# DLRM tower in fp32 on one core: layer 3 with the activations stationary, its result as a column of sample pairs

## Chip, cores and metric

The kernel runs on 1 core of one Trainium2 chip. The metric is the device time of one execution in microseconds (us); lower is better. A time "before" is the median of three executions on the chip.

## What is computed

For 2048 samples, 26 embedding rows of 128 numbers are gathered and put behind a dense row of 128. All pairs of the 27 rows are multiplied (a Gram matrix of each sample, its upper triangle of 351 numbers kept), and a small MLP follows. The change touches only the last line.

```python
e = jnp.stack([tbl_0[ids[:, 0]], ..., tbl_25[ids[:, 25]]], axis=1)
combined = jnp.concatenate([dense[:, None, :], e], axis=1)      # (2048, 27, 128)
interactions = jnp.einsum('bfd,bgd->bfg', combined, combined)   # upper triangle: 351
h = jnp.concatenate([dense, interactions_flat, dense], axis=1)  # (2048, 607)
h = jnp.maximum(h @ W_top1 + b_top1, 0.0)                       # 512
h = jnp.maximum(h @ W_top2 + b_top2, 0.0)                       # 256
y = h @ W_top3                                                  # (2048, 1)
```

## The kernel before

The batch is cut into 8 blocks of 256 samples (`BLOCKS`, `BLOCK`), each of two tiles of 128. Every engine has its own hand-written instruction stream, and semaphores tie the streams together; no scheduler moves anything. What each stream does for block n:

- **GpSimd (POOL)** gathers 17 of the 26 embedding rows of each sample by indirect DMA, one DMA a tile and table (line 369), into one of three row buffers. It waits only until TensorE has transposed the tile that used the buffer before.
- **VectorE (DVE)** builds the one-hot masks by which TensorE selects rows of the nine small tables (line 600, a ring of 24 masks), moves some transposes into X (line 561), takes the low part of a split, and folds the Gram results into rows of pairs with 26 short 32x32 transposes (line 632, in the last block line 646, twice 26 of half the width). The folds of a block start when its last Gram product is done.
- **ScalarE (ACT)** moves the selected rows (line 441) and transposes (line 377) into X, rounds to fp32r (lines 455, 464, 470), makes h2, layer 2's result with bias and ReLU (line 478), and copies layer 3's result out of PSUM (`y_out`, line 485).
- **TensorE (PE)** selects (lines 733 and 734, fp32r), transposes (lines 755 and 781), makes the Gram products (line 770: fp32, 32 stationary and 26 moving columns, four at a time in four 32-column strips of the array), and runs layers 1 and 2 (line 787) and layer 3 (line 821) of the block before, n - 1, in between. The last block's layers 1 and 2 stand at lines 835 and 851. The profile shows a pair of instructions for each matmul: PEld (LDWEIGHTS, the load of the stationary operand) and PE (MATMUL). A plain fp32 matmul, as at lines 770 and 821, is two such pairs.
- **SyncE (SP)** loads the dense rows, the ids and the weights, and stores y (lines 346 and 348). Before a store it waits for ScalarE's copy.

Layer 3 stands in TensorE's stream at one place of a block: behind the last transposes of tile 2n + 1 and ahead of the selections of block n + 1. h2 lies in SBUF as 128 partitions (a hidden unit of one half) x 2 halves x 256 samples. In the old form a column of the weight W_top3 is the stationary operand, with one column, and 256 samples are the moving operand:

```python
for k in range(M2):
    pe.wait_ge(s_h2, M2 * n + k + 1)
    last = nc.tensor.matmul(ps[0:1, M3_BANK, 0:BLOCK], w3_sb[:, k:k + 1],
                            h2[:, k, :], start=k == 0, stop=k == M2 - 1)
```

The result is one row of 256 numbers on one partition of PSUM bank 2, which ScalarE copies to SBUF. Behind this copy ScalarE makes `dense_T_hi` (line 455), VectorE makes `dense_T_lo` of that (line 564), and in the last block TensorE (`last_dense`) and VectorE's folds stand behind it.

Of the kernel before, what the change touches and what calls it, by code (L numbers as in the profile page):

```python
# [4 lines left out]
P = 128  # L5
# [4 lines left out]
TILE = 128  # L10
BLOCK = 2 * TILE
TILES = BATCH // TILE
BLOCKS = BATCH // BLOCK
PAIR_ROWS = FEATS * (FEATS - 1) // 2
HID1, HID2 = 512, 256
M1, M2 = HID1 // P, HID2 // P
# [62 lines left out]
M3_BANK = 2  # L79
# [13 lines left out]
def dlrm_kernel(nc, dense, ids, ids_kept, tables, w1, b1, w2, b2, w3, identity, pick, shifts, out):  # L93
# [5 lines left out]
    ids_v = ids.rearrange("(t p) f -> p t f", p=TILE)  # L99
    ids_pairs_v = ids_kept.rearrange("(k c) -> k c", c=2 * BLOCK)  # L100
    ids_lists_v = ids_kept.rearrange("(i c) -> i c", c=BLOCK)
    out_v = out.rearrange("(n b) o -> n o b", b=BLOCK)

    ctx = ExitStack()
    with ctx:
        room = [16512]

        def at(name, shape, dt, offset):
            return nc.alloc_sbuf_tensor_at(name, shape, dt, offset=offset)

        def sb(name, shape, dt=fp32):
            size = 4
            for n in shape[1:]:
                size *= n
            offset = room[0]
            room[0] += -(-size // 32) * 32
            return at(name, shape, dt, offset)

        def sem(name):
            return ctx.enter_context(nc.semaphore(name))  # L120
# [11 lines left out]
        w3_sb = sb("w3_sb", [P, M2])  # L132
        b2_sb = sb("b2_sb", [P, M2])
        y_at = room[0]
        y = sb("y", [1, 2, BLOCK])

        early = room[0]
        pairs_T_hi = sb("pairs_T_hi", [P, NK, BLOCK], f32r)
# [5 lines left out]
        h2 = sb("h2", [P, M2, BLOCK])  # L144
# [41 lines left out]
        ps = ctx.enter_context(nc.psum_tensor("ps", [P, 8, 512], fp32))  # L186
# [19 lines left out]
        s_out = [sem(f"s_out{b}") for b in range(2)]  # L206
# [29 lines left out]
        s_h2 = sem("s_h2")  # L236
        s_m3 = sem("s_m3")
        s_y = sem("s_y")
# [9 lines left out]
        def first_pair(n):  # L248

            return (n * NS + 6) // 2 if n else PE_PAIRS  # L250
# [5 lines left out]
        def tile_groups(t, g):  # L256
            return t * NG + g + 1
# [29 lines left out]
        @block.sync  # L287
        def _(sp):
            def load_dense(t):
                sp.dma_start(rows[:, t % SLOTS, 0, :], dense_v[t]).then_inc(s_dense[t % SLOTS], 16)  # L290

            def load_ids(k):
                sp.dma_start(ids_i[0:ROWS_P, k % ID_BUFS, :],
                             ids_pairs_v[k:k + 1, :].broadcast_to([ROWS_P, 2 * BLOCK])).then_inc(s_ids[k % ID_BUFS], 16)

            def more_ids(k0, k1):
                for k in range(k0 + ID_BUFS, min(k1 + ID_BUFS, PAIRS)):
                    sp.wait_ge(s_idp, k - ID_BUFS + 1 - PE_PAIRS)
                    load_ids(k)

            def load_raw(i):
                f = KEPT[i]
                table = tables[f].rearrange("(p c) d -> p c d", c=CHUNKS[f])
                for p0, p1 in RAW_PARTS:
                    sp.dma_start(raw[i][p0:p1], table[p0:p1]).then_inc(s_raw[i], 16)

            sp.dma_start(idx[:, 0, :], ids_v[:, 0]).then_inc(s_idx0, 16)
            sp.dma_start(pick_raw[:, :, :], pick).then_inc(s_pick, 16)
            sp.wait_ge(s_ones, 1)
            sp.dma_start(first_i[1:, :], ids_lists_v[0:FIRST]).then_inc(s_first, 16)  # L310
            load_raw(0)
            sp.dma_start(shift[:, :], shifts).then_inc(s_shift, 16)
            sp.dma_start(idx[:, 1:, :], ids_v[:, 1:]).then_inc(s_idx, 16)
            load_raw(1)
            load_dense(0)
            sp.dma_start(ident[:, :], identity).then_inc(s_ident, 16)
            for i in range(2, NS):
                load_raw(i)
            sp.wait_ge(s_pick_r, 1)
            load_dense(1)  # L320
            for k in range(PE_PAIRS, PE_PAIRS + ID_BUFS):
                load_ids(k)
            sp.dma_start(w3_sb[:, :], w3).then_inc(s_bias, 16)
            sp.dma_start(b2_sb[:, :], b2).then_inc(s_bias, 16)
            sp.wait_ge(s_lo, EARLY_RAWS)
            sp.dma_start(w1d[:, 0, :], w1[0:P, :]).then_inc(s_w1d, 16)
            sp.dma_start(w1d[:, 1, :], w1[P + PAIR_ROWS:, :]).then_inc(s_w1d, 16)
            for k, (_, n, row) in enumerate(K1):
                sp.dma_start(w1p[0:n, k, :], w1[P + row:P + row + n, :]).then_inc(s_w, 16)
            sp.dma_start(w1p[BIAS_ROW:BIAS_ROW + 1, NK - 1, :], b1).then_inc(s_w, 16)  # L330
            sp.dma_start(w2_raw[:, :, :], w2.rearrange("(m p) n -> p m n", p=P)).then_inc(s_w2, 16)
            sp.wait_ge(s_idp_pe, PE_PAIRS)
            load_dense(2)
            for n in range(BLOCKS):
                pair0, pair1 = first_pair(n), first_pair(n + 1)
                more_ids(pair0, pair0 + 2)
                for t in (2 * n, 2 * n + 1):
                    if t + SLOTS < TILES:
                        sp.wait_ge(s_tr, tile_groups(t, 0))
                        load_dense(t + SLOTS)  # L340
                    if t % 2 == 0:
                        more_ids(pair0 + 2, pair1 - 1)
                more_ids(max(pair0 + 2, pair1 - 1), pair1)
                if n >= 1:
                    sp.wait_ge(s_y, n)
                    sp.dma_start(out_v[n - 1], y[:, (n - 1) % 2]).then_inc(s_out[(n - 1) % 2], 16)
            sp.wait_ge(s_y, BLOCKS)
            sp.dma_start(out_v[BLOCKS - 1], y[:, (BLOCKS - 1) % 2]).then_inc(s_out[(BLOCKS - 1) % 2], 16)
            for b in range(2):
                sp.wait_ge(s_out[b], 16 * (BLOCKS // 2))  # L350
# [24 lines left out]
        def _(act):  # L375
# [47 lines left out]
            def split_weights():  # L423
                act.wait_ge(s_lo, NS)
                act.wait_ge(s_w_sum, 1)
                nc.scalar.copy(w1s_hi[:, :], w1d[:, 0]).then_inc(s_w_hi, 1)
                act.wait_ge(s_w, 16 * (NK + 1))
                for k, (_, n, _) in enumerate(K1):
                    n += k == NK - 1
                    nc.scalar.copy(w1p_hi[0:n, k], w1p[0:n, k]).then_inc(s_w_hi, 1)  # L430
                act.wait_ge(s_w2, 16)
                nc.scalar.copy(w2_hi[:, :, :], w2_raw[:, :, :]).then_inc(s_w_hi, 1)
# [24 lines left out]
            def pairs_T_out(n):  # L457
                for k, (_, rows_k, _) in enumerate(K1):
                    act.wait_ge(s_pt, NK * n + k + 1)
                    if n == 0 and k == 0:  # L460
                        act.wait_ge(s_fixed, 3)
                    if n >= 1 and k == 0:
                        act.wait_ge(s_m1, M1 * n)
                    nc.scalar.copy(pairs_T_hi[0:rows_k, k], ps[0:rows_k, PT_BANKS[k], 0:BLOCK]).then_inc(s_pt_hi, 1)
# [16 lines left out]
            def y_out(n):  # L481
                act.wait_ge(s_m3, n + 1)
                if n >= 2:
                    act.wait_ge(s_out[n % 2], 16 * (n // 2))
                nc.scalar.copy(y[:, n % 2], ps[0:1, M3_BANK, 0:BLOCK]).then_inc(s_y, 1)

            act.wait_ge(s_pick, 16)
            nc.scalar.copy(pick_r[:, :, :], pick_raw[:, :, :]).then_inc(s_pick_r, 1)
# [65 lines left out]
            for m in range(M2):  # L554
                h2_out(BLOCKS - 1, m)
            y_out(BLOCKS - 1)

        @block.vector
# [141 lines left out]
        def _(pe):  # L700
# [115 lines left out]
                    last.then_inc(s_m2, 1)  # L816

            def layer3(n):
                for k in range(M2):
                    pe.wait_ge(s_h2, M2 * n + k + 1)  # L820
                    last = nc.tensor.matmul(ps[0:1, M3_BANK, 0:BLOCK], w3_sb[:, k:k + 1],  # L821
                                            h2[:, k, :], start=k == 0, stop=k == M2 - 1)
                last.then_inc(s_m3, 1)
# [25 lines left out]
            def last_layer2(n):  # L849
                def product(m, k, w, x, start=False, stop=False):  # L850
                    return nc.tensor.matmul(ps[:, M2_BANKS[m], 0:BLOCK], w[:, k, m * P:(m + 1) * P], x[:, k],  # L851
                                            start=start, stop=stop)

                for k in range(M1):
                    pe.wait_ge(s_h1_hi, M1 * n + k + 1)
                    for m in range(M2):
                        product(m, k, w2_hi, h1_hi, start=k == 0)
                        product(m, k, w2_lo, h1_hi)
                pe.wait_ge(s_h1_lo, M1 * (n + 1))
                for m in range(M2):  # L860
                    for k in range(M1):
                        last = product(m, k, w2_hi, h1_lo, stop=k == M1 - 1)
                    last.then_inc(s_m2, 1)
# [5 lines left out]
            for n in range(BLOCKS):  # L869
                t = 2 * n  # L870
# [69 lines left out]
            last = BLOCKS - 1  # L940
# [1 line left out]
            pair_transposes(last)  # L942
            last_layer1(last)
            last_layer2(last)
            layer3(last)


_TABLES = [f"tbl_{i}" for i in range(FEATS - 1)]
# [37 lines left out]
```

## Time and profile before

| | us |
|---|---|
| median of 3 executions | 378.59 |
| lowest, highest | 378.52, 380.7 |
| the profiled execution, its own time | 376.43 |
| its span (first to last instruction) | 374.6 |
| TensorE busy in the span | 342.4 (91%) |
| VectorE busy | 302.3 (81%) |
| GpSimd busy | 262.6 (70%) |
| ScalarE busy | 177.5 (47%) |

The span is what the profile's rows add up to; 1.83 us of the profiled execution lie around it. Times of rows are counted from the start of the span. Busy time counts work alone, no waits for semaphores. TensorE's busy time is a union of overlapping spans, since matmuls are pipelined: the length of one MATMUL is a latency, and what it costs is the distance from one start to the next.

### The profile page before, as it was taken

To read this page: it belongs to the slowest core of one execution; us is meant where nothing else is said; L and a number is where in the kernel's file an instruction comes from. 1 tells how busy PE (TensorE), PEld (TensorE's weight loads), DVE (VectorE), ACT (ScalarE), POOL (GpSimd) and SP (SyncE) were. 2 spreads that over 40 slices of the span, in tenths; PEclk is the share of its full clock that TensorE was granted. 3 is DMA by queue.
4 is the path that set the end of the run, shared out by engine and by line. 5 is a ranking of instruction groups with operands and counts; after the bars stand their busy time and mean duration, and the time that the engine had idled before them with its cause. 6 is when DMAs were issued, how large, how long until landed. Compare 5 with 4: busy or idle time off the path is not lost.

```text
span 374.6 us, 14497 instructions
## 1 busy us (share of the span) xinstructions
PE 342.4 (91%) x6276; PEld 310.2 (83%) x6276; DVE 302.3 (81%) x935; ACT 177.5 (47%) x293; POOL 262.6 (70%) x276
## 2 busy tenths in 40 slices
PE   2788759999989999999999999999999999999967
PEld 1777548998789978999789977899789987899756
DVE  1899867997889959998799959799599968995281
ACT  5599681444434542544544542354523543354403
POOL 5787777777777777777777777777777777777100
PEclk9999979999999999999999999899999999999999
DMA  7997633243332443243332433133342333212000
GB/s 166 259 254 203 183 101 80 55 114 85 87 82 59 103 99 84 55 108 90 81 91 59 105 95 87 53 90 90 85 109 55 87 85 83 55 53 55 18 4 0
DMA packets 20391, 34.74 MB, mean 93 GB/s; under 512 B 7651, under 2 KB 10357, under 8 KB 20328
## 3 DMA queue, kind: packets, MB, share of 16 engines
q0 software_dynamic: 8704, 17.84, 21.2%
q1 hardware_dynamic: 11624, 15.98, 14.5%
q8 instruction: 49, 0.80, 0.9%
q14 instruction: 14, 0.11, 0.1%
HBM read 33.79 MB, written 0.01 MB: 90 GB/s over the span
## 4 chain that ended last, share of the span: by engine, by line
PE 74%; POOL 10%; DVE 7%; issue 5%; ACT 2%; DMA 2%; ACTq 0%; POOLq 0%
PE ps L787 17%; PE ps L733 16%; PE ps L734 15%; PE ps L770 12%; POOL rows L369 10%; PE ps L755 8%; DVE pairs L632 5%; PE ps L821 2%; PE ps L781 2%; DVE pairs L646 2%; DMA rows<-in_tbl,idx 1%; PE ps L835 1%; ACT X L377 1%; PE ps L851 1%; ACT ps L381 1%
## 5 line engine op out<-in xcount | busy, mean ns | idle before, releaser
L369 POOL DMA_INDIRECT rows<-in_tbl,idx x272 | 262.4, 965 | 84.8 <-issue 80.1
L600 DVE TENSOR_SCALAR onehot<-ps 125x256 fp32r<-125x256 f32 x590 | 200.9, 418 | 0.3
L733 PE MATMUL ps<-onehot,table_hi 125*128 125x256 f32 x608 | 158.7, 297 | 6.7 <-DVE onehot L600 4.0
L734 PE MATMUL ps<-onehot,table_lo 125*128 125x256 f32 x608 | 152.2, 287 | 0.0
L733 PEld LDWEIGHTS ps<-onehot,table_hi 125*128 125x128 f32 x608 | 118.1, 194 | 14.1 <-issue 12.0
L734 PEld LDWEIGHTS ps<-onehot,table_lo 125*128 125x128 f32 x608 | 118.4, 195 | 0.0
L441 ACT COPY X<-ps 128x256 f32<-128x256 f32 x72 | 48.5, 697 | 96.5 <-PE ps L734 65.8
L561 DVE COPY X<-ps 128x512 f32<-128x512 f32 x28 | 33.5, 1195 | 39.1 <-PE ps L755 39.1
L770 PE MATMUL ps<-X 128*32 128x26 f32 x4096 | 58.1, 195 | 6.9 <-issue 4.5
L770 PEld LDWEIGHTS ps<-X 128*32 128x32 f32 x4096 | 45.8, 111 | 22.4 <-issue 12.6
L377 ACT COPY X<-ps 128x384 f32<-128x384 f32 (+1 forms) x52 | 54.4, 1054 | 14.2 <-PE ps L755 13.2
L755 PE MATMUL ps<-ident,rows 128*128 128x128 f32 x288 | 45.7, 281 | 6.2 <-ACT X L377 4.9
L755 PEld LDWEIGHTS ps<-ident,rows 128*128 128x128 f32 x288 | 32.4, 142 | 8.2 <-issue 5.6
L632 DVE STREAM_TRANSPOSE pairs<-ps 128x64 f32<-128x64 f32 x182 | 27.4, 222 | 7.9 <-PE ps L770 7.6
L381 ACT ACTIVATE ps<-ids_i,shift 125x512 f32<-125x512 int32 (+1 forms) x37 | 23.0, 632 | 14.4 <-DVE onehot L600 14.4
L787 PE MATMUL ps<-pairs_T_hi,w1p_hi 123*128 123x256 f32 (+1 forms) x84 | 23.8, 283 | 0.0
L787 PE MATMUL ps<-pairs_T_lo,w1p_hi 123*128 123x256 f32 (+1 forms) x84 | 23.6, 281 | 0.0
L787 PE MATMUL ps<-pairs_T_hi,w1p_lo 123*128 123x256 f32 (+1 forms) x84 | 23.6, 281 | 0.0
L470 ACT ACTIVATE h_hi<-ps 128x256 fp32r<-128x256 f32 x32 | 12.4, 387 | 21.9 <-PE ps L787 18.5
L478 ACT ACTIVATE h<-ps,b_sb 128x256 f32<-128x256 f32 x16 | 7.6, 475 | 27.3 <-PE ps L787 25.0
L787 PE MATMUL ps<-h_hi,w_hi 128*128 128x256 f32 x56 | 19.2, 344 | 0.0
L564 DVE TENSOR_TENSOR table_lo<-raw,table_hi 125x1024 fp32r<-125x1024 f32 (+1 forms) x9 | 11.6, 1288 | 7.8 <-ACT table_hi L421 7.8
(60 smaller groups left out, 295.4 us busy)
## 6 DMA issues: line engine op xcount, KB each, us to landing
ids_i<-in_ids_kept SPq DMA_DIRECT2D x31, 250.0 KB
rows<-in_tbl,idx POOLq DMA_INDIRECT x272
raw<-in_tbl SPq DMA_DIRECT2D x7, 448.0 KB
raw<-in_tbl SPq DMA_DIRECT2D x2, 560.0 KB
rows<-in_dense SPq DMA_DIRECT2D x16, 64.0 KB
w1d<-in_w SPq DMA_DIRECT2D x2, 256.0 KB, 10.9
w_raw<-in_w SPq DMA_DIRECT2D x1, 512.0 KB, 13.6
w1p<-in_w SPq DMA_DIRECT2D x2, 246.0 KB
```

Source lines behind the costliest of these rows:

```text
L369: nc.gpsimd.indirect_dma_start(out=rows[:, t % SLOTS, GATHERED.index(col), :], out_offset=None, in_=tables[col - 1], in_offset=bass.Indire ...
L377: return nc.scalar.copy(dst, src)
L381: return nc.scalar.activation(dst, src, func, bias=shift[0:ROWS_P, at_c:at_c + 1])
L441: nc.scalar.copy(X[:, :, 1 + KEPT[j]], selected(j)).then_inc(s_sel_out, 1)
L561: return nc.vector.tensor_copy(dst, src)
L600: nc.vector.tensor_scalar(onehot[0:ROWS_P, q % RING, :], ps[0:ROWS_P, ID_BANKS[i // 2 % 2], half], float(c), None, ALU.is_equal).then_inc( ...
L632: nc.vector.transpose(pairs[:, :, a:a + 32], src).then_inc(s_fold, 1)
L733: nc.tensor.matmul(selected(j), table_hi[0:ROWS_P, AT[f] + c, :], hot, start=c == 0, stop=False)
L734: nc.tensor.matmul(selected(j), table_lo[0:ROWS_P, AT[f] + c, :], hot, start=False, stop=c == last_c).then_inc(s_used, 1)
L755: last = nc.tensor.transpose(ps[:, TR_BANKS[t % 2][g], j * TILE:(j + 1) * TILE], rows[:, t % SLOTS, GATHERED.index(col), :], ident[:, :])
L770: last = nc.tensor.matmul(ps[32 * s:32 * s + 32, GRAM_BANKS[u], j * COLS:(j + 1) * COLS], X_flat[:, a:a + 32], X[:, b, 0:COLS], start=True ...
L787: last = nc.tensor.matmul(dst, w, x, start=s, stop=e)
```

## The change

For the first seven blocks layer 3 has h2 as the stationary operand, 128 samples at a time, and one column of the weight as the moving operand. The 128 samples are every second one of the block (`t::2`), so that partition p of the result holds samples 2p and 2p + 1 in two columns. ScalarE copies 128 x 2 numbers in place of 1 x 256, and SyncE stores them as 128 pieces of 8 bytes in place of one piece of 1 KB. The wait on h2 is one for both halves. The last block keeps the old form under the name `last_layer3`. Nothing changes its place in any stream.

```diff
+    out_cols_v = out.rearrange("(n p t) o -> n p (t o)", t=2, p=TILE)
...
+        y_cols = sb("y_cols", [P, 2, 2])
...
                 if n >= 1:
                     sp.wait_ge(s_y, n)
-                    sp.dma_start(out_v[n - 1], y[:, (n - 1) % 2]).then_inc(s_out[(n - 1) % 2], 16)
+                    sp.dma_start(out_cols_v[n - 1], y_cols[:, (n - 1) % 2]).then_inc(s_out[(n - 1) % 2], 16)
...
-                nc.scalar.copy(y[:, n % 2], ps[0:1, M3_BANK, 0:BLOCK]).then_inc(s_y, 1)
+                if n < BLOCKS - 1:
+                    nc.scalar.copy(y_cols[:, n % 2], ps[:, M3_BANK, 0:2]).then_inc(s_y, 1)
+                else:
+                    nc.scalar.copy(y[:, n % 2], ps[0:1, M3_BANK, 0:BLOCK]).then_inc(s_y, 1)
...
             def layer3(n):
+                pe.wait_ge(s_h2, M2 * (n + 1))
+                for t in range(2):
+                    for k in range(M2):
+                        last = nc.tensor.matmul(ps[:, M3_BANK, t:t + 1], h2[:, k, t::2],
+                                                w3_sb[:, k:k + 1], start=k == 0, stop=k == M2 - 1)
+                last.then_inc(s_m3, 1)
+
+            def last_layer3(n):
                 for k in range(M2):
                     pe.wait_ge(s_h2, M2 * n + k + 1)
                     last = nc.tensor.matmul(ps[0:1, M3_BANK, 0:BLOCK], w3_sb[:, k:k + 1],
...
-            layer3(last)
+            last_layer3(last)
```

TensorE's stream at the end of block 1's transposes of tile 3, before. The shape is that of the output (partitions x columns); `rows` are gathered rows, `h_67` is h2, `w_sb` is the weight of layer 3:

```order
L770 MATMUL ps<-X 32x26 x16
L755 MATMUL ps<-ident,rows 128x128 x4
L770 MATMUL ps<-X 32x26 x16
L755 MATMUL ps<-ident,rows 128x128 x3
L821 MATMUL ps<-h_67,w_sb 1x256 x2
L733 MATMUL ps<-onehot,table_hi 128x256
L734 MATMUL ps<-onehot,table_lo 128x256
```

The same place after the change (`h_68` is h2; lines have moved by 6 or 7):

```order
L776 MATMUL ps<-X 32x26 x16
L761 MATMUL ps<-ident,rows 128x128 x4
L776 MATMUL ps<-X 32x26 x16
L761 MATMUL ps<-ident,rows 128x128 x3
L828 MATMUL ps<-w_sb,h_68 128x1 x4
L739 MATMUL ps<-onehot,table_hi 128x256
L740 MATMUL ps<-onehot,table_lo 128x256
```

Two matmuls with a 1 x 256 result became four with a 128 x 1 result, between the same neighbours.

ScalarE's stream around the copy of layer 3's result in block 1, before:

```order
L478 ACTIVATE h_67<-ps,b_sb 128x256 x2
L377 COPY X<-ps 128x4x128
L377 COPY X<-ps 128x3x128 x2
L381 ACTIVATE ps<-ids_i,shift 125x512
L485 COPY y<-ps 1x256
L455 CAST dense_T_hi<-X 128x256
```

And after the change:

```order
L481 ACTIVATE h_68<-ps,b_sb 128x256 x2
L380 COPY X<-ps 128x4x128
L380 COPY X<-ps 128x3x128 x2
L384 ACTIVATE ps<-ids_i,shift 125x512
L489 COPY y_cols<-ps 128x2
L458 CAST dense_T_hi<-X 128x256
```

Only the shape of the copy differs; `dense_T_hi` still stands right behind it.

## Rows read from the trace of the kernel before

**Rows 1.** The page: busy time of each engine, and the chain that ended last

```profile
PE 342.4 (91%) x6276; PEld 310.2 (83%) x6276; DVE 302.3 (81%) x935; ACT 177.5 (47%) x293; POOL 262.6 (70%) x276
PE 74%; POOL 10%; DVE 7%; issue 5%; ACT 2%; DMA 2%; ACTq 0%; POOLq 0%
```

**Rows 2.** Timeline, TensorE around layer 3: start us, length us, instruction, forms, count, idle before

```profile
97.28 0.55 PE L755 MATMUL ps<-ident,rows 128*128 128x128 f32 x3
97.76 1.02 PE L821 MATMUL ps<-h,w_sb 128*1 128x256 f32 x4
98.72 0.39 PE L733 MATMUL ps<-onehot,table_hi 125*128 125x256 f32 x1
98.94 0.28 PE L734 MATMUL ps<-onehot,table_lo 125*128 125x256 f32 x1
99.06 0.28 PE L733 MATMUL ps<-onehot,table_hi 125*128 125x256 f32 x1
```

**Rows 3.** Timeline, TensorE: transposes followed by fp32r matmuls

```profile
77.85 0.60 PE L755 MATMUL ps<-ident,rows 128*128 128x128 f32 x4
78.21 0.36 PE L787 MATMUL ps<-dense_T_hi,w1s_hi 128*128 128x256 f32 x1
78.41 0.28 PE L787 MATMUL ps<-dense_T_hi,w1s_lo 128*128 128x256 f32 x1
78.52 0.28 PE L787 MATMUL ps<-dense_T_lo,w1s_hi 128*128 128x256 f32 x1
```

**Rows 4.** By line and form, loads of stationary operands: duration ns min/median/max

```profile
L821 PEld LDWEIGHTS ps<-h,w_sb x32: 79/82/83, 97.8 to 372.1; 128*1 128x1 f32 x32
L770 PEld LDWEIGHTS ps<-X x4096: 105/110/158, 42.2 to 359.3; 128*32 128x32 f32 x196
L733 PEld LDWEIGHTS ps<-onehot,table_hi x608: 186/188/337, 10.5 to 343.0; 125*128 125x128 f32 x152
L755 PEld LDWEIGHTS ps<-ident,rows x288: 137/140/230, 24.2 to 353.3; 128*128 128x128 f32 x144
```

**Rows 5.** Timeline, a quarter of a Gram unit: its 32 matmuls and its 32 loads

```profile
101.39 0.45 PE L770 MATMUL ps<-X 128*32 128x26 f32 x32
101.39 0.35 PEld L770 LDWEIGHTS ps<-X 128*32 128x32 f32 x32
```

**Rows 6.** Timeline, two successive loads, of 128 and of 123 columns

```profile
97.28 0.20 PEld L755 LDWEIGHTS ps<-ident,rows 128*128 128x128 f32 x2
363.18 0.29 PEld L781 LDWEIGHTS ps<-ident,pairs 128*123 128x123 f32 x2 [2.93 <-DVE pairs L646]
```

**Rows 7.** VectorE's waits: us in total, times, longest

```profile
DVE pairs L632 <- PE ps L770: 7.6, 7, 2.0
```

**Rows 8.** Timeline, the shortest wait of VectorE before a block's folds

```profile
149.66 0.54 DVE L632 STREAM_TRANSPOSE pairs<-ps 128x64 f32<-128x64 f32 x3 [0.32 <-PE ps L770]
```

**Rows 9.** Timeline, GpSimd near the end of tile 9's gathers

```profile
218.07 0.94 POOL L369 DMA_INDIRECT rows<-in_tbl,idx  x1 [0.30 <-issue]
219.32 0.94 POOL L369 DMA_INDIRECT rows<-in_tbl,idx  x1 [0.30 <-issue]
220.56 0.94 POOL L369 DMA_INDIRECT rows<-in_tbl,idx  x1 [0.30 <-PE ps L755]
```

**Rows 10.** The chain in order of time: a gather's landing, and last transposes of tiles 5, 9, 15

```profile
49.06 4.82 DMA rows<-in_tbl,idx
...
140.06 0.48 PE ps L755 x3
...
224.14 0.48 PE ps L755 x3
...
353.24 0.48 PE ps L755 x3
```

**Rows 11.** Timeline of all engines, the last block behind layer 3

```profile
353.64 1.02 PE L821 MATMUL ps<-h,w_sb 128*1 128x256 f32 x4
353.75 0.92 ACT L377 COPY X<-ps 128x384 f32<-128x384 f32 x1 [1.00 <-PE ps L755]
354.71 0.36 ACT L485 COPY y<-ps 1x256 f32<-1x256 f32 x1
354.98 0.70 ACT L455 CAST dense_T_hi<-X 128x256 fp32r<-128x256 f32 x1
355.71 0.66 DVE L564 TENSOR_TENSOR dense_T_lo<-X,dense_T_hi 128x256 fp32r<-128x256 f32 x1 [1.64 <-ACT dense_T_hi L455]
```

**Rows 12.** Timeline and windows: a stall of TensorE, and the clock behind it

```profile
235.06 0.18 PE L770 MATMUL ps<-X 128*32 128x26 f32 x1 [1.45 <-issue]
235.50:238.90 3.40, 3.40 (x18) 3.40 (x17) 3.40 (x25) 1.18 (x3) 2.73 (x3) 0.50 0.24 63
```

**Rows 13.** SyncE's issues of DMAs, by line: 128 partitions, and y

```profile
L290 SPq DMA_DIRECT2D rows<-in_dense x16: 346/352/4432, 6.5 to 292.7; - x16
L346 SPq DMA_DIRECT2D out<-y x7: 238/239/316, 99.6 to 355.1; - x7
```

## The prediction

> **What bounds the kernel now.** I read the page first: TensorE is busy for 91% of the span and is 74% of the chain that ended last, VectorE is 81% busy and GpSimd 70% with 10% of the chain [rows 1]. The reader is to see that time taken from TensorE counts, unless VectorE or GpSimd is close behind. The timeline of TensorE around layer 3 comes next [rows 2], since a MATMUL's length there is a latency and only the distance between starts is a cost. Last I ask who would be late if TensorE were early: VectorE before its folds [rows 7, 8], GpSimd's gathers [rows 9, 10] and ScalarE's copy in the last block [rows 11].
>
> **What layer 3 costs before.** The three transposes end at 97.28 + 0.55 = 97.83, and each is 0.27 long (the two in rows 3 that overlap end so too), so the last starts at 97.56. From there to the second selection matmul at 98.94 are 1.38 us [rows 2]. Within it: 0.20 to the first layer 3 matmul, where one transpose by itself takes 0.11 (0.55 less 0.27 over two distances, less the first, exposed load); four matmuls of 0.213 each ((1.02 - 0.378) / 3, which is 512 passes at 2.4 GHz); and 0.22 between the first two selection matmuls in place of 0.12, since the first load of the selection is not hidden. Two changes of the array's shape, to one stationary column and back, cost some 0.09 each on top.
>
> Without layer 3 the same stretch would be as another place shows it [rows 3]: the last of four transposes starts at 77.85 + 0.60 - 0.27 = 78.18, the second fp32r matmul at 78.41, 0.23 us, with nothing exposed. So layer 3 costs 1.38 - 0.23 = 1.15 us a block.
>
> **What it costs after.** Four plain fp32 matmuls are eight pairs of a load and a MATMUL, by the two pairs of each in line 821 (four for its two matmuls). A MATMUL with one moving column is next to nothing, so the pace is that of eight loads of 128 stationary columns. The trace of before has no such load, and I bound it by its neighbours. A plain fp32 load takes 82 ns with one column and 110 with 32 [rows 4]: 28 ns for 31 columns, or 0.9 ns each, so one of 128 columns should take about 82 + 127 x 0.9 = 196. The fp32r load of 128 columns takes 188. Loads of that length run at a distance of 0.12 from start to start (98.94 to 99.06), where the matmul of 256 columns over them is hardly shorter. The Gram products say that plain fp32 loads and short MATMULs overlap and that their pace is the load's: (0.45 - 0.19) / 31 x 4 = 0.033 us for each set of four strips [rows 5], near the 0.028 of 32 columns and well under a load and 52 passes one after the other (0.028 + 0.022). So I take 0.118 for each pair.
>
> Then from the last transpose's start: 0.11 for it, 8 x 0.118 up to the first selection matmul, 0.118 to the second: 1.17 us. All shapes are 128 stationary columns, so no change of the array's shape is left, and the first load runs under the last transpose, as in rows 3. The saving is 1.38 - 1.17 = **0.21 us** a block. One wait for both halves of h2 adds nothing, as an earlier wait ahead of tile 2n + 1's transposes has covered both already.
>
> Both ends of the unknown. Cheapest: the load runs as fast as that of line 755's transposes, which also are fp32 with 128 columns and have two loads within 0.20 of which the second lasts 0.14, so 0.06 from start to start [rows 6]. Then 0.11 + 7 x 0.06 + 0.11 + 0.12 = 0.76, a saving of 0.62. Dearest: each load stands exposed behind its MATMUL, as the first of a selection does (0.22, rows 2). Then 0.11 + 8 x 0.22 + 0.12 = 1.99, a loss of 0.61. The stationary operand is read with a step of two numbers, which no row of before shows; these two ends hold for that as well. I stay at 0.118, since it is the row nearest in columns and in length, and the one that the slope of the plain fp32 loads meets.
>
> On the load I weigh a rule of the Trainium skill: "TensorE: Matmul & The Clock Gate", section LDWEIGHTS, gives columns / 1.2 ns, so 107 ns here; the trace agrees within 11 ns on fp32r, and by it the saving would be 0.30 a block. Its section on fast weight load gives that to loads of 128 columns that are not fp32. Here the trace stands against the page: an fp32 load of 128 columns, line 755's, has 0.06 where one of 123 columns has 0.29 - 0.19 = 0.10 [rows 6].
>
> **Does the saving pass on?** Behind layer 3 come selections and Gram products, and VectorE's folds wait for the last of these: 7 waits of 7.6 us in total [rows 7]. The shortest is 0.32 [rows 8], over 0.21, so VectorE hides nothing in the six blocks from 1 to 6 and folds start 0.21 sooner in each. 6 x 0.21 = 1.26 us. The gathers are the other rival for the bound: GpSimd issues one each 1.25 us without a pause (218.07, 219.32, 220.56), whatever TensorE does, and two tiles of 17 take 42.5 us, while TensorE takes (353.24 - 140.06) / 5 = 42.6 a block [rows 9, 10]: near each other, so the room matters. Tile 9's last gather begins at 219.32 and its last transposes at 224.14 [rows 9, 10]: 4.8 us, and only three layers 3 stand before it in the stream, 0.63 us at this price. A gather's landing in the chain took 4.82 us from its issue [rows 10], but that was while the weights were being loaded. So there is cover.
>
> In block 7 the work behind layer 3 is different [rows 11]: TensorE waits for ScalarE's copy of the last transposes (353.75 + 0.92 = 354.67) whatever layer 3 does. But ScalarE's y (354.71), then `dense_T_hi` (354.98), `dense_T_lo` and the folds are a chain to the end. Before, layer 3's result is there 0.20 + 3 x 0.213 + 0.38 = 1.22 after the last transpose's start. After, 0.11 + 7 x 0.118 + 0.17 = 1.10 (0.17 is what a MATMUL lasts beyond its columns, 0.38 - 0.21). So y starts 0.12 sooner, ahead of which ScalarE is free, as its next instruction can start some 0.2 before the copy ends. The copy of y holds the next instruction for 0.27 (354.71 to 354.98); 2 columns in place of 256 make this 0.05 to 0.27, and I take 0.14, the middle. 0.12 + 0.13 = 0.25 us.
>
> SyncE's issue goes from 0.24 us (y) to some 0.35, the price of a load of 128 partitions [rows 13]; SyncE waits most of its time, and a slot of y is needed again only two blocks later, so 0. The Trainium skill, "DMA: Bandwidth & Descriptors", section Specifications, puts line rate at 512 B and above, with a read-modify-write below; pieces of 8 bytes speak against this change, but nothing waits for the first six stores, and the seventh has 18 us until the end.
>
> **Sum.** 1.26 + 0.25 = 1.5 us. The profiled execution, at 376.43, would take 374.9. It lies 2.2 under the median of 378.59, and I take the 1.5 from the median: **377.1 us**, 0.4% less.
>
> **Rivals.**
> - *Fast loads.* The plain fp32 load of 128 columns is as quick as line 755's. 0.62 a block, but VectorE's wait caps it in at least one block at 0.32 [rows 8]; 5 x 0.62 + 0.32 + 0.3 = 3.7 us, so 374.9. For it: same type and column count. Against it: fp32r loads of 128 columns are slow, and line 755 is a transpose.
> - *Exposed loads (the other side).* Each MATMUL of one column has to be through before the next load starts, or a read with a step is slow. It decides above 1.38 - 0.23 = 1.15 us for eight pairs, so above 0.144 each; at 0.22, 0.61 lost in six blocks and about as much less 0.13 in the last: 4.1 us, so 382.7. Against it: the Gram products' pace [rows 5].
> - *Nothing passes on.* If VectorE or the gathers take over, the six blocks' saving is hidden and 0.25 is left: 378.3. Against it: rows 7 to 10.
> - *A stall elsewhere.* At 233.6 TensorE stood for 1.45 us for no cause in the profile, and then the granted clock was 0.50 for 3.4 us, 1.2 GHz [rows 12]. It cost 1.45 + 1.7 = 3.1 us. TensorE's stream gets 14 matmuls longer, so such a stall can fall elsewhere, go, or come twice: 377.1 - 3.1 = 374.0, or 380.2.
>
> **Chances.** Forecast 0.60, fast loads 0.13, exposed loads 0.06, nothing passes on 0.10, stall gone 0.05, stall twice 0.06. A difference within 1% (3.8 us) is about what a measurement of this kernel can't tell from no change. Faster by more than that, under 374.8: the stall gone, and half of the fast loads, 0.12. Slower, over 382.4: the exposed loads and a little of the rest, 0.07. Within: 0.81. The range goes from 374.6 (below fast loads) to 380.0 (nearly the doubled stall), leaving out the exposed loads and most of the case without the stall.
>
> **What would show it.** Right: eight loads of line 828 a block, each near 190 ns and 0.118 apart; about 1.17 us from the last transpose to the second selection matmul, and 0.12, not 0.22, between the first two selection matmuls; VectorE's waits before the folds shorter by 0.21, none at zero; ScalarE's copy of y under 0.3 in its hold on the next instruction. Wrong: loads 0.06 or 0.22 apart; a gap of 0.2 or 0.3 at either border of layer 3, by which the step between fp32 and fp32r would cost; TensorE waiting for gathers; or a stall with a clock of 0.50 at another place.

## The result, and the profile after

| | before | after |
|---|---|---|
| median of 22 executions, us | 378.59 | 382.94 |
| lowest, highest | 375.55, 384.58 | 378.46, 389.07 |
| ratio to before, 95% interval | | 1.010 (1.0079 to 1.0121) |
| span of the profiled execution | 374.6 | 380.9 |

The change makes the kernel 1.0% slower: 4.4 us between the medians, where 1.5 us less were forecast, and outside the range. The medians hold all 22 executions; the ratio leaves out the slow ones, over 1.5% above the fastest: five after, one before. A profiled execution is one draw; its span grew by 6.3 us.

First the place that was changed. The timeline of TensorE around layer 3 in block 1, after (start us, length us, instruction, forms, count):

```profile
97.34 0.55 PE L761 MATMUL ps<-ident,rows 128*128 128x128 f32 x3
97.73 1.00 PE L828 MATMUL ps<-w_sb,h 128*128 128x1 f32 x8
98.59 0.37 PE L739 MATMUL ps<-onehot,table_hi 125*128 125x256 f32 x1
98.79 0.28 PE L740 MATMUL ps<-onehot,table_lo 125*128 125x256 f32 x1
98.91 0.28 PE L739 MATMUL ps<-onehot,table_hi 125*128 125x256 f32 x1
```

The last transpose starts at 97.34 + 0.55 - 0.27 = 97.62, the second selection matmul at 98.79: 1.17 us, as forecast, against 1.38 before [rows 2]. The eight matmuls are (1.00 - 0.26) / 7 = 0.11 apart by this row, whose first start is early; over all seven blocks the median distance of two starts is 0.118. The gaps of 0.20 and 0.31 at the borders are gone. By line, the loads and ScalarE's copy (duration ns min/median/max):

```profile
L828 PEld LDWEIGHTS ps<-w_sb,h x56: 195/196/198, 97.6 to 357.5; 128*128 128x128 f32 x56
L489 ACT COPY y_cols<-ps x7: 161/161/174, 99.3 to 357.8; 128x2 f32<-128x2 f32 x7
```

The load takes 196 ns, what the slope from 1 to 32 columns gave [rows 4], with a step of two samples at no price. The copy takes 0.16 in place of 0.36, and in block 7 holds the next instruction for 0.06 in place of 0.27:

```profile
356.76 1.00 PE L828 MATMUL ps<-w_sb,h 128*128 128x1 f32 x8
356.96 0.93 ACT L380 COPY X<-ps 128x384 f32<-128x384 f32 x1 [1.00 <-PE ps L761]
357.80 0.16 ACT L489 COPY y_cols<-ps 128x2 f32<-128x2 f32 x1
357.86 0.71 ACT L458 CAST dense_T_hi<-X 128x256 fp32r<-128x256 f32 x1
```

So the compute side did what was said. The time came from elsewhere. TensorE's waits with no cause that the profile can name ("issue"), after and before (us in total, times, longest):

```profile
PE ps L776 <- issue: 9.2, 12, 2.1
PE ps L739 <- issue: 2.7, 4, 1.0
PE ps L761 <- issue: 0.6, 1, 0.6
```

```profile
PE ps L770 <- issue: 4.5, 8, 1.4
PE ps L733 <- issue: 0.3, 1, 0.3
```

12.5 us against 4.8. Where they stand is in the timeline, here in Gram products behind the stores of blocks 0 and 4 and behind the last store of columns (the number in brackets is the idle time before the row):

```profile
107.21 0.69 PE L776 MATMUL ps<-X 128*32 128x26 f32 x58 [1.56 <-issue]
...
279.81 0.73 PE L776 MATMUL ps<-X 128*32 128x26 f32 x46 [1.70 <-issue]
...
363.53 0.86 PE L776 MATMUL ps<-X 128*32 128x26 f32 x77 [2.09 <-issue]
```

These rows lie 5 to 9 us behind a store. The first has a counterpart before, so the place is not new, only the length:

```profile
106.34 0.66 PE L770 MATMUL ps<-X 128*32 128x26 f32 x54 [0.57 <-issue]
```

The stall at 279.81 is followed by a granted clock of 0.50, 1.2 GHz, as the one of before was [rows 12]. The windows (us; busy time and count of PE, PEld, DVE, ACT, POOL; clock, DMA share, GB/s) show this and a second low stretch, in the tail:

```profile
280.10:283.40 3.30, 3.30 (x47) 3.24 (x35) 2.82 (x20) 1.19 (x2) 2.39 (x4) 0.50 0.24 62
368.80:372.10 3.30, 3.27 (x16) 3.19 (x16) 1.09 (x3) 0.61 (x3) 0.00 (x0) 0.50 0.00 0
```

And the DMA queues of the page, after, then before (packets, MB, share of 16 engines' span). q0 is GpSimd's gathers, q8 the instructions:

```profile
q0 software_dynamic: 8704, 17.84, 23.2%
q8 instruction: 50, 0.82, 1.0%
```

```profile
q0 software_dynamic: 8704, 17.84, 21.2%
q8 instruction: 49, 0.80, 0.9%
```

The same 8704 gather packets took 0.232 x 380.9 = 88.4 us of the engines' time in place of 0.212 x 374.6 = 79.4 (0.219 x 378.7 = 82.9 when the changed kernel was profiled again, in e10). So the gathers were slower. The packets of q1, SyncE's loads and stores, were not, in sum: 0.143 x 380.9 = 54.5 us against 0.145 x 374.6 = 54.3.

The packets of q8 show what TensorE waits for at issue. The 49 before and 50 after hold 16 KB of instructions each, and TensorE has 12552 and 12608 instructions, so about 256 to a packet: they are TensorE's own. By the packets' times in the traces, each wait at issue of 0.3 us or more behind the first 58 us ends shortly after such a packet: the twelve of the profile after 1.2 to 1.9 us behind the packet's end, the four of before 1.2 to 1.6. Here are the packet ahead of the restart at 106.34 before (104 to 107 us), the one ahead of 107.21 after (104 to 107), and the one ahead of 363.53 after (360 to 363):

```profile
q8 instruction: 1, 0.02, 1.8%
q8 instruction: 1, 0.02, 3.3%
q8 instruction: 1, 0.02, 4.5%
```

As a share of 16 engines over 3 us these are 0.86, 1.58 and 2.16 us for the same 16 KB. The longest q8 packet took 1.42 us before and 2.20 after, the longest gather packet 1.54 and 3.12.

The one thing on the DMA side that the change touched is the store of y, whose issue takes longer too [rows 13]:

```profile
L349 SPq DMA_DIRECT2D out<-y_cols x7: 361/367/371, 99.7 to 358.0; - x7
```

### The profile page after: what moved, and what is told of

The parts are those of the page before. It is cut to its first block, busy times and chain, and to the rows that moved or that the text cites. A ratio compares the mean times of both kernels' runs of the same rounds, so it can differ in the third digit from the quotient of the medians.

```text
span 380.9 us, 14553 instructions
## 1 busy us (share of the span) xinstructions
PE 346.7 (91%) x6304; PEld 320.1 (84%) x6304; DVE 302.6 (79%) x935; ACT 175.5 (46%) x293; POOL 264.2 (69%) x276
## 3 DMA queue, kind: packets, MB, share of 16 engines
q0 software_dynamic: 8704, 17.84, 23.2%
## 4 chain that ended last, share of the span: by engine, by line
PE 76%; POOL 10%; issue 6%; DVE 4%; DMA 2%; ACT 1%; POOLq 0%
PE ps L793 17%; PE ps L739 17%; PE ps L740 15%; PE ps L776 13%; POOL rows L372 10%; PE ps L761 8%; DVE pairs L638 3%; PE ps L787 2%; PE ps L849 2%; PE ps L828 2%; DMA rows<-in_tbl,idx 1%; DVE pairs L652 1%; PE ps L865 1%; ACT X L380 1%; DMA idx<-in_ids 0%
## 5 line engine op out<-in xcount | busy, mean ns | idle before, releaser
L739 PEld LDWEIGHTS ps<-onehot,table_hi 125*128 125x128 f32 x608 | 119.5, 197 | 9.9 <-issue 8.4
L740 PEld LDWEIGHTS ps<-onehot,table_lo 125*128 125x128 f32 x608 | 119.9, 197 | 0.0
L776 PEld LDWEIGHTS ps<-X 128*32 128x32 f32 x4096 | 47.5, 112 | 29.8 <-issue 19.2
L776 PE MATMUL ps<-X 128*32 128x26 f32 x4096 | 60.7, 196 | 12.6 <-issue 9.2
L380 ACT COPY X<-ps 128x384 f32<-128x384 f32 (+1 forms) x52 | 54.5, 1053 | 14.6 <-PE ps L761 14.2
L761 PE MATMUL ps<-ident,rows 128*128 128x128 f32 x288 | 47.0, 287 | 4.0 <-ACT X L380 2.7
L761 PEld LDWEIGHTS ps<-ident,rows 128*128 128x128 f32 x288 | 33.2, 145 | 6.5 <-issue 4.5
L638 DVE STREAM_TRANSPOSE pairs<-ps 128x64 f32<-128x64 f32 x182 | 27.4, 222 | 10.8 <-PE ps L776 10.5
## 6 DMA issues: line engine op xcount, KB each, us to landing
w1d<-in_w SPq DMA_DIRECT2D x2, 256.0 KB, 11.1
```

The lines of the kernel that those rows point to most:

```text
L380: return nc.scalar.copy(dst, src)
L638: nc.vector.transpose(pairs[:, :, a:a + 32], src).then_inc(s_fold, 1)
L739: nc.tensor.matmul(selected(j), table_hi[0:ROWS_P, AT[f] + c, :], hot, start=c == 0, stop=False)
L740: nc.tensor.matmul(selected(j), table_lo[0:ROWS_P, AT[f] + c, :], hot, start=False, stop=c == last_c).then_inc(s_used, 1)
L761: last = nc.tensor.transpose(ps[:, TR_BANKS[t % 2][g], j * TILE:(j + 1) * TILE], rows[:, t % SLOTS, GATHERED.index(col), :], ident[:, :])
L776: last = nc.tensor.matmul(ps[32 * s:32 * s + 32, GRAM_BANKS[u], j * COLS:(j + 1) * COLS], X_flat[:, a:a + 32], X[:, b, 0:COLS], start=True ...
```

## Experiments

Ratios are to the kernel before on the same chip, with 95% intervals. In the texts below, theory A is that the stores of small pieces hold up TensorE's instructions, theory B that TensorE's new matmuls or longer stream do.

**e1, the changed kernel with the old store.** The same compute, but one row of 1 KB is stored:

```diff
-sp.dma_start(out_cols_v[n - 1], y_cols[:, (n - 1) % 2])
+sp.dma_start(out_v[n - 1], y[:, (n - 1) % 2])     # y set to zero once
```

> Layer 3, ScalarE's copy and TensorE's stream are those of the changed kernel; SyncE stores one row of 1 KB in place of 128 pieces of 8 bytes (it leaves out: the first seven blocks of y are not stored, zeros are). Theory A, the pieces delay the fetches of TensorE's instructions: the loss goes with the pieces and the saving stands alone, 378.6 - 1.5 = 377.1 us, idle of TensorE at issue behind 60 us back from 10.8 to about 4.5 us. Theory B, TensorE's longer stream or the new matmuls themselves bring the stalls: it stays at 382 to 383 us, with idle at issue near 10.

Measured: 376.17 us, ratio 0.992 (0.9886 to 0.9949). Faster than before by 2.8 us, so theory B falls, and the loss is the store's. Idle at issue is 7.3 us in sum over the whole profiled execution, in 13 waits of at most 1.0 us, against 4.8 us in 9 waits of at most 1.4 before:

```profile
PE ps L777 <- issue: 4.0, 8, 1.0
PE ps L740 <- issue: 2.4, 3, 1.0
PE ps L762 <- issue: 0.9, 2, 0.6
```

**e2, the kernel before with the new store.** The other way round:

```diff
-sp.dma_start(out_v[n - 1], y[:, (n - 1) % 2])
+sp.dma_start(out_cols_v[n - 1], y_cols[:, (n - 1) % 2])   # y_cols set to zero once
```

> The kernel before on every compute engine; only SyncE's seven stores take 128 pieces of 8 bytes, from a tile of zeros (it leaves out: the first seven blocks of y are not stored). Theory A: slower by the loss without the saving, 378.6 + 4.4 + 1.5 = 384.5 us. Theory B: 378.6 us, no change, as TensorE's stream is that of before.

Measured: 391.04 us, ratio 1.030 (1.0256 to 1.0338): the sign of theory A, at twice its size. 12 us for seven stores that carry 1 KB each. TensorE waits 11.1 us at issue:

```profile
PE ps L773 <- issue: 9.0, 11, 2.1
PE ps L736 <- issue: 2.1, 3, 1.0
```

The clock is lower too, 0.960 over the span against 0.986. Behind the first 58 us it has four stretches at 0.50, each of which begins within 1.1 us of the end of a wait at issue (columns as above):

```profile
107.70:111.10 3.40, 3.40 (x66) 3.35 (x55) 2.65 (x19) 1.18 (x2) 2.60 (x3) 0.50 0.25 63
240.80:244.20 3.40, 3.40 (x16) 3.28 (x16) 3.17 (x23) 1.18 (x2) 2.51 (x3) 0.50 0.25 58
329.60:333.00 3.40, 3.40 (x18) 3.40 (x17) 3.40 (x25) 1.13 (x3) 2.64 (x3) 0.50 0.24 61
370.50:380.70 10.20, 8.19 (x82) 7.84 (x70) 4.85 (x30) 1.50 (x4) 0.00 (x0) 0.50 0.01 2
```

That is 20.4 us at half the clock, where before has 3.4. If TensorE's pace halves in them, they cost 10.2 us in place of 1.7; with 11.1 - 4.8 = 6.3 us of waits at issue this makes 14.8, near the 388.6 - 374.6 = 14.0 by which the span grew.

**e4, pieces that are read.** The kernel before with its row store, and behind each of seven a load of 128 pieces of 8 bytes:

```diff
 sp.dma_start(out_v[n - 1], y[:, (n - 1) % 2])
+sp.dma_start(pieces[:, n - 1], w3)
```

> The kernel before with its row store, and behind each of the first seven a load of 128 pieces of 8 bytes from HBM into SBUF that nothing uses. If the number of pieces is what delays the instruction fetches, it costs as much as the piece store: 384 us or so. If it is the writing of pieces to HBM, 378.6 us, within 0.5. Theory B says 378.6 too.

Measured: 378.71 us, ratio 1.000 (0.9971 to 1.0029). The count of pieces, their descriptors and SyncE's longer issue cost nothing that can be told. What is left is the writing to HBM.

**e5, pieces 64 bytes apart.** As e2, spread over the output:

```diff
-sp.dma_start(out_cols_v[n - 1], y_cols[:, (n - 1) % 2])
+sp.dma_start(out_far_v[:, 2 * n - 2:2 * n], y_cols[:, (n - 1) % 2])   # (p s), s = 16
```

> As e2 (the kernel before, stores of 128 pieces of 8 bytes of zeros), but the pieces lie 64 bytes apart in the output, so that no two share 64 bytes (it leaves out: the first seven blocks of y are not stored, zeros go over other samples). Theory A1, pieces of one store conflict because sixteen DMA engines write into the same short stretch of memory: the loss shrinks from 12 us to under 4, so 379 to 383. Theory A2, each small write has its own price wherever it lies: 391 us again.

Measured: 378.51 us, ratio 0.999 (0.9965 to 1.0009). The whole 12 us are gone, with the same 128 writes of 8 bytes. So the price is not one for each small write. (SyncE also waits for earlier stores before the last one, here and in e6, where the stores overlap; nothing on the other engines hangs on that.)

```profile
PE ps L774 <- issue: 5.2, 6, 1.4
PE ps L759 <- issue: 0.6, 1, 0.6
PE ps L737 <- issue: 0.2, 1, 0.2
```

**e6, pieces of 64 bytes.** As e2, with a tile of 16 numbers on each partition, side by side:

```diff
-sp.dma_start(out_cols_v[n - 1], y_cols[:, (n - 1) % 2])
+sp.dma_start(out_all_v, y_cols[:, 0])                     # 128 x 64 bytes
```

> As e2, with 128 pieces of 64 bytes in place of 8, side by side over the whole output of 8 KB (it leaves out: the first seven blocks of y are not stored). Theory A1: no two pieces share 64 bytes, so under 383 us. Theory A2, a price for each piece under 512 bytes: 391 us. If the bytes counted it would be more than 391.

Measured: 378.75 us, ratio 1.000 (0.9971 to 1.0026). Neighbours are harmless where no two share 64 bytes. Both e5 and e6 also spread a store over 8 KB in place of 1 KB, so that fewer writes fall into any short stretch; e2 has 8 bytes from piece to piece, these two have 64, and no run lies between.

**e7, a quarter of the pieces.** As e2 with 32 partitions:

```diff
-sp.dma_start(out_cols_v[n - 1], y_cols[:, (n - 1) % 2])
+sp.dma_start(out_cols_v[n - 1, 0:32], y_cols[0:32, (n - 1) % 2])
```

> As e2 with 32 partitions only, so 32 pieces of 8 bytes a store in place of 128. A price for each piece: a quarter of the 12 us, so 382 us. A price for each store that is not one row: 391 us. A queue of pieces at one place of memory, whose length squared counts: near 379.5.

Measured: 390.65 us, ratio 1.024 (1.0185 to 1.0288), so by the ratios four fifths of e2's loss (0.024 of 0.030) with a quarter of its pieces. The first and third expectations fail. The second gave the number, 391, but not the reason, since e5 and e6 store no row either and cost nothing. In e2 and e7 alike eight pieces share each 64 bytes; the price goes with how close the pieces lie and far less with their number.

```profile
PE ps L773 <- issue: 12.7, 9, 2.8
PE ps L736 <- issue: 1.6, 2, 1.0
PE ps L737 <- issue: 0.3, 1, 0.3
```

**e9, stores of 127 partitions and of 1.** The changed kernel:

```diff
-sp.dma_start(out_cols_v[n - 1], y_cols[:, (n - 1) % 2])
+for p0, p1 in ((0, P - 1), (P - 1, P)):
+    sp.dma_start(out_cols_v[n - 1, p0:p1], y_cols[p0:p1, (n - 1) % 2])
```

> The changed kernel with each store cut in two, of 127 partitions and of 1 (the Trainium skill, DMA: Bandwidth & Descriptors, section on why a DMA increments its semaphore by 16, says that a DMA over 127 partitions runs on one DMA engine). Theory A1, several engines write into the same 64 bytes at once: with one engine the conflict is gone, and the saving of e1 comes back, 376 to 378 us. Theory A3, small writes into the same 64 bytes cost by themselves, from whatever engine: 383 us or more.

Measured: 394.77 us, ratio 1.042 (1.0387 to 1.0449), far slower than the changed kernel. The queue rows tell whether a store runs on one engine here. Before, after and e9:

```profile
q1 hardware_dynamic: 11624, 15.98, 14.5%
q1 hardware_dynamic: 12618, 15.98, 14.3%
q1 hardware_dynamic: 12520, 15.98, 13.8%
```

A store before is two packets, its row and one of 4 bytes. After has 994 more, 142 a store: 128 pieces and 16 of 4 bytes, less those two. e9 has 896 more, 128 a store: 128 pieces and 2 of 4 bytes, less those two. If each engine that takes part closes with one packet of 4 bytes, the DMAs of e9 ran on one engine each. Then the reading that several engines get in each other's way (A1) falls, and small writes side by side cost in a row as well (A3). The profiled execution is the slowest of e9, 400.67 us, and its stalls are the longest of all:

```profile
PE ps L777 <- issue: 16.8, 16, 4.3
PE ps L740 <- issue: 2.3, 3, 1.0
PE ps L762 <- issue: 0.6, 1, 0.6
```

**e10 and e11, why e2 lost more than the changed kernel.** The changed kernel again, beside e9, and the changed kernel with pieces of zeros:

```diff
-sp.dma_start(out_cols_v[n - 1], y_cols[:, (n - 1) % 2])
+sp.dma_start(out_cols_v[n - 1], zeros[:, (n - 1) % 2])    # e11
```

> The changed kernel itself, on the chip of this comparison. If chips don't matter: 382.9 within 1 us. If the price of a store depends on the chip, so that e2 (391) and the changed kernel (382.9) differ by it: 388 to 389 us, e2's 391 less the saving of 2.8.

> The changed kernel with its 128 pieces of 8 bytes, but from a tile of zeros as in e2 (it leaves out: the first seven blocks of y are not stored). If what is written does not matter: the time of e10_changed_again within 1 us. If e2's zeros are what made its stores dearer: 388 us.

Measured: 383.65 us, ratio 1.015 (1.0109 to 1.0188), and 382.61 us, ratio 1.010 (1.0066 to 1.0135). The zeros don't explain it. The chip is unlikely to: the changed kernel cost about the same on this chip as in the first comparison, and e2 and e7 lost 12 and 9 to 12 us on two others; but the changed kernel was not run on the chip of e2. The same stores cost 383.65 - 376.17 = 7.5 us on top of the new layer 3 and 12 on top of the old one. The profiles put the difference in the clock: behind the first 58 us e2 has 20.4 us at 0.50, e10 10.2 and the profile after 6.8. Why the clock falls more often there is open.

**e3, e8 and e12, the new layer 3 without such stores.** e3 keeps the 14 columns of seven blocks in SBUF, transposes them once and stores 14 rows of 512 bytes:

```diff
+            pair_transposes(last)
+            pe.wait_ge(s_y, BLOCKS - 1)
+            nc.tensor.transpose(ps[0:14, 7, 0:TILE], y_cols[:, :], ident[:, :])
...
-h2[:, k, t::2]
+h2[:, k, t * TILE:(t + 1) * TILE]
```

> The new layer 3 with contiguous halves of 128 samples; the 14 columns are kept in SBUF, transposed once on TensorE in the tail and stored as 14 rows of 512 bytes. Theory A: the saving of 0.21 us in six blocks and 0.25 in the last, plus seven stores fewer, less at most 0.1 for the transpose: 377.1 us, faster than both kernels. Theory B: 382 to 383 us, as the changed kernel.

Measured: 378.39 us, ratio 0.997 (0.9932 to 1.0000). The sign is A's again; the gain is 1.3 us by the ratio, less than e1's 3.1. e8 asks whether the step explains that:

```diff
-h2[:, k, t * TILE:(t + 1) * TILE]
+h2[:, k, t::2]
```

> As e3 (columns kept, transposed once in the tail), but the stationary halves are read with a step of two samples as in the changed kernel (it changes: samples come out in another order). If the step costs nothing, as the 0.118 us from start to start with it says: e3's time again, 378.4 within 1. If e1 beat e3 (376.2 against 378.4) because of the contiguous halves, this one comes to 376.2.

Measured: 377.66 us, ratio 0.996 (0.9936 to 0.9992). So e3's ratio again, and the step has no price. e12 turns the columns of each block on VectorE and stores 8 pieces of 128 bytes:

```diff
+nc.vector.transpose(y_parts[:, (n - 1) % 2], y_cols[:, (n - 1) % 2])   # before the folds
...
-sp.dma_start(out_cols_v[n - 1], y_cols[:, (n - 1) % 2])
+for s in range(4):
+    sp.dma_start(out_parts_v[n - 1, s], y_parts[32 * s:32 * s + 2, (n - 1) % 2])
```

> The new layer 3 with contiguous halves; VectorE turns a block's two columns by one 32x32 transpose (four blocks, 128 x 32) in its wait before the folds, and SyncE stores 8 pieces of 128 bytes in four DMAs. No two pieces share 64 bytes. Theory A3: no loss from the stores, the saving of layer 3 remains less at most 0.25 us a block for the transpose where VectorE's wait does not cover it, so 376.5 to 378 us, faster than both kernels. If any piece under 512 bytes had a price: slower than before.

Measured: 376.92 us beside 378.06 for the kernel before, ratio 0.997 (0.9941 to 1.0004). Three forms of the new layer 3 without the stores thus gain 0.3 to 0.4% (ratios 0.9966, 0.9964, 0.9972), 1.1 to 1.4 us, at the edge of what can be told for each alone. e1 gained 0.8%, of which 1.5 us were forecast; its interval ends at 0.9949 and the others' reach to 0.9932 to 0.9941, so they may be one and the same.

## Why the prediction was wrong

- **Cost of layer 3 before and after**: right, 1.38 and 1.17 us around it. The pace of the loads, 0.118 us, and their length were taken from the right neighbours, and neither the fast nor the exposed loads came about.
- **The saving passes on**: right as far as runs tell. With the stores out of the way it is 1.1 to 1.4 us in three forms and 2.8 us in e1, for 1.5 forecast. VectorE's waits before the folds did not shrink in the changed kernel, 10.5 us in seven for 7.6 before [rows 7], but without the stores of small pieces they did: 5.8 in e1, 6.9 in e8, 6.6 in e12, where 6.3 was forecast.
- **ScalarE's copy**: under-sized. Its hold went from 0.27 to 0.06, not to 0.14; 0.08 us more in the last block.
- **SyncE's store, "so 0"**: this is the step that failed. It asked who waits for the store and how long its issue takes, and both were right: 0.367 us of issue, and nothing waits for the first six. It did not ask what the store does to other transfers. The seven stores cost 6.8 to 7.5 us in the changed kernel against e1 (382.94 - 376.17, and 383.65 - 376.17), 4.6 to 5.3 against e3 (378.39), and 12 in the kernel before (e2). The loads of e4 show that descriptors and issue are free, e5 and e6 that pieces 64 bytes apart or 64 bytes long are free too: the price needs small writes closer together than that.
- **The Trainium skill's line** on read-modify-write below 512 bytes ("DMA: Bandwidth & Descriptors", Specifications) had been weighed only for the store itself. It points the right way, but the size does not decide: 128 writes of 8 bytes 64 bytes apart, and 128 of 64 bytes, all below 512, cost nothing that 0.3% can show.
- **The rival of stalls**: the stalls were seen, and priced at 3.1 us each with the clock, but as chance with TensorE's longer stream as their cause. e1, with that stream and without the pieces, had no wait at issue over 1.0 us.
- **Exposed loads** gave 382.7, close to the measured time, by a mechanism that did not occur. A time that fits is no evidence for its rival: the first rows of the profile after exclude it.

What links the writes to TensorE's stalls can be read from the traces. TensorE's instructions come as q8 packets of 16 KB, and of the 98 waits at issue of 0.3 us or more behind the first 58 us in the fourteen profiles, 89 end 1.0 to 1.9 us behind one. In the eight profiles without stores of 8 bytes side by side (before, e1, e3, e4, e5, e6, e8, e12) the longest q8 packet takes 1.4 to 1.8 us and the longest gather packet 1.4 to 2.0. In the six with them (after, e2, e7, e9, e10, e11) these are 2.2 to 4.4 and 2.8 to 4.5. So single transfers are held up, and when one carries instructions, TensorE runs dry; then the clock falls. The other nine waits, in e2, e7, e9 and e11 and of up to 1.7 us, have no such packet ahead of them, and no run changed q8 alone. Open too are why the price is 7.5 us on one kernel and 12 on the other beyond what the clock takes, at which distance between 8 and 64 bytes it ends, whether the sharing of 64 bytes or the number of writes in a short stretch decides, and which part of the chip serialises the writes.

## What to carry to other kernels

A transfer for which nobody waits can still set the time: ask what shape it has at its far end. Where an output is written in pieces of a few bytes that lie side by side, turn it on chip first, so that no two pieces share 64 bytes; pieces of 8 bytes 64 apart, of 64 bytes (e5, e6) and of 128 (e12) cost nothing here, and nothing in between was tried. Where TensorE idles at issue, look at the packets of the instruction queue ahead of the restart. For stationary and moving operands, price each form by the distance from start to start, loads included; a matmul with one moving column costs its load.

## What the runs showed of the hardware

- Seven stores of 128 pieces of 8 bytes, adjacent in HBM, cost 12 us (ratio 1.030); with 32 pieces 1.024; 64 bytes apart 0.999; as 64-byte pieces 1.000; the same pieces read 1.000; as 127 and 1 partitions on the changed kernel 1.042.
- A plain fp32 pair of a load with 128 stationary columns and a MATMUL with one column runs at 0.118 us from start to start, with the load at 196 ns, and its neighbours of 128 columns need no gap.
- TensorE's instructions came as packets of 16 KB on q8, about 256 instructions each. Its waits at issue ended 1.2 to 1.9 us behind such a packet (all 16 of 0.3 us or more in the profiles before and after, behind the first 58 us). With stores of 8 bytes side by side the longest such packet took 2.2 to 4.4 us in place of 1.4 to 1.8.
- With the work of every compute engine as before but for one memset (e2), such stores brought the mean granted clock over the span from 0.986 to 0.960, with 20.4 us at 0.50 behind the first 58 us in place of 3.4.
- SyncE's issue of a store took 0.37 us for 128 partitions and 0.24 for one row; ScalarE's copy from PSUM 0.16 us for 128 x 2 and 0.36 for 1 x 256.
